# q and k of attention 0 handled by halves of the heads, and the first k and q of attention 1 turned with crossed copies from ScalarE

**Profile.** The page is one execution under the profiler, slowest core; times in us unless marked ns, Lnnn a source line. Parts: engine busy times, 40 slices in busy tenths (PEclk is TensorE's granted clock), DMA queues, the critical chain, the costliest instruction groups (busy, mean ns, idle before and its releaser), DMA issues.

```text
span 175.4 us, 2420 instructions; the slowest of 8 cores (173.9 to 175.4 us)
## 1 busy us (share of the span) xinstructions
PE 165.1 (94%) x777; PEld 125.6 (72%) x777; DVE 123.5 (70%) x292; ACT 93.9 (54%) x260; POOL 80.7 (46%) x74
## 2 busy tenths in 40 slices
PE   6999989999999999999999999999999999999950
PEld 2375879989996744775788888888888888784410
DVE  4398977958731799796679996789496755206693
ACT  2039848738711673506627455664959678911411
POOL 6833991593893000570000558299998651600000
PEclk9998888888876888888888888888888888888885
DMA  4888999800068760000000000000000000000000
GB/s 104 257 228 225 294 364 273 266 16 0 7 139 278 153 143 0 0 0 0 2 0 4 0 0 0 0 4 4 0 0 0 0 0 0 4 0 0 0 2 30
DMA packets 9548, 12.26 MB, mean 70 GB/s; under 512 B 1048, under 2 KB 7872, under 8 KB 9280
## 3 DMA queue, kind: packets, MB, share of 16 engines
q1 hardware_dynamic: 9392, 11.98, 24.4%
q10 hardware_dynamic: 144, 0.13, 0.2%
HBM read 11.95 MB, written 0.16 MB: 69 GB/s over the span
## 4 chain that ended last, share of the span: by engine, by line
PE 82%; DVE 10%; DMA 2%; ACT 2%; issue 1%; SPq 0%; DVEq 0%
PE sc L360 31%; PE work L360 24%; PE ov L360 13%; PE tp L364 10%; PE tp L360 3%; DMA first<-in_w_qk 2%; PE tp L529 1%; DVE stats L995 1%; ACT wide L728 1%; DVE stats L1178 0%; DVE mean L997 0%; DVE wide L1264 0%; DVE probs L1139 0%; DVE xattnT L1212 0%; ACT probs L945 0%
## 5 line engine op out<-in xcount | busy, mean ns | idle before, releaser
L1610 POOL TENSOR_TENSOR drive<-drive,wide 128x512 f32<-128x512 f32 x8 | 10.2, 1274 | 34.6 <-DVE drive L1123 34.6
L856 ACT ACTIVATE probs<-sc,neg_max 128x256 f32<-128x256 f32 x32 | 14.9, 472 | 19.3 <-DVE neg_max L1394 19.3
L360 PE MATMUL sc<-second,first 128*128 128x256 f32 x64 | 21.9, 455 | 0.0
L360 PE MATMUL sc<-w_o,inner 128*128 128x256 f32 x64 | 19.5, 437 | 0.0
L1603 POOL TENSOR_TENSOR drive<-du,wide 128x1024 f32<-128x1024 f32 x8 | 18.8, 2358 | 0.5
L1394 DVE TENSOR_REDUCE neg_max<-sc 128x2 f32<-128x512 f32 x16 | 10.9, 684 | 10.2 <-PE sc L360 10.2
L360 PE MATMUL work<-x3T,w_q 128*128 128x256 f32 x64 | 18.0, 436 | 0.0
L360 PE MATMUL ov<-first,v 128*128 128x256 f32 x56 | 17.1, 436 | 0.0
L360 PEld LDWEIGHTS work<-x3T,w_q 128*128 128x128 f32 x64 | 14.2, 223 | 2.6
L360 PE MATMUL work<-zeros 128*128 128x512 bf16 x46 | 14.3, 470 | 1.7 <-DVE zeros L1411 1.7
L360 PEld LDWEIGHTS sc<-second,first 128*128 128x128 f32 x64 | 12.6, 223 | 4.5 <-issue 2.5
(11 more groups left out here) (260 smaller groups left out, 362.6 us busy)
## 6 DMA issues: line engine op xcount, KB each, us to landing
w_q<-in_w_q SPq DMA_DIRECT2D x1, 2048.0 KB, 13.6
w_o<-in_w_o SPq DMA_DIRECT2D x1, 2048.0 KB, 19.6
wide<-rows_scratch SPq DMA_DIRECT2D x4, 512.0 KB, 9.3
wide<-rows_scratch SPq DMA_DIRECT2D x4, 256.0 KB, 10.1
first<-in_w_qk SPq DMA_DIRECT2D x2, 256.0 KB, 4.5
w_f<-in_w_f SPq DMA_DIRECT2D x2, 256.0 KB, 8.0
w_k<-in_w_k SPq DMA_DIRECT2D x1, 512.0 KB, 9.3
w_v<-in_w_v SPq DMA_DIRECT2D x1, 512.0 KB, 11.8
```

Of the source, the lines that this page charges most:

```text
L360: return pe.matmul(out_, lhsT, rhs, start=first, stop=last)
L856: ins = nc.scalar.activation(probs1[:, h % 3, t, :], bk.ap[:, t * T:(t + 1) * T], ACT.Exp, bias=neg_max1[:, h, t:t + 1], accum_out=sums1[: ...
L1610: g.tensor_tensor(st, st, c_rep[:, k, :, :], ALU.mult).then_inc(pool_step, 1)
```

**Old kernel.**

| | before |
|---|---|
| time, median of 3 runs | 177.33 us (177.32 to 177.53) |
| time of the profiled execution, and the span of its slowest core | 177.22 us, 175.4 us |
| spans of the 8 cores | 173.9 to 175.4 us |
| TensorE (PE) busy | 165.1 us, 94% |
| VectorE (DVE) busy | 123.5 us, 70% |
| ScalarE (ACT) busy | 93.9 us, 54% |
| GpSimd (POOL) busy | 80.7 us, 46% |
| share of the chain that ended last | PE 82%, DVE 10%, DMA 2%, ACT 2% |
| granted TensorE clock, mean | 0.81 to 0.82 of full |

**Reference program.**

```python
x = _layernorm(x + _L0_attn_ref(x, Wqkv, WO))            # 16 heads of 16, causal
x = _layernorm(x + _L0_xattn_ref(x, ctx, Wq, bq, Wk, bk))
x = _layernorm(x + _L0_ffn_ref(x, weight, bias))         # ternary weights
x = _layernorm(x + _L1_attn_ref(x, Wq, Wk, Wv, Wo))      # 16 heads of 128, 4 of k and v
x = _layernorm(x + _L1_xattn_ref(ctx, x, ...))           # convolution of ctx, scan over time
x = _layernorm(x + _L1_ffn_ref(x, ...))                  # float8
# attention 0
q, k, v = split(x @ Wqkv.T)                              # heads of 16
q = q * cos + rotate_half(q) * sin                       # k likewise
scores = q @ k.T / sqrt(16), causal; out = (softmax(scores) @ v) @ WO.T
# attention 1
q = q * cos + rotate_half(q) * sin; k likewise           # rotate_half swaps halves of 64
```

**Patch.** The loads, the projection, the turn and the split of q and k in attention 0 go by halves of the heads (8 heads of q and 8 of k, both row tiles) and no longer by row tiles. The weights come in two halves, the second after the table of cosines. The transposes of pairs 0 to 2 need the first half alone and stand ahead of the projections of the context and of the state-space input; the second half is split within the first heads. There are 3 filler matmuls where there were 7. The state-space input has another PSUM bank. The drain of pair 0 is shared by ScalarE and VectorE by partitions. In attention 1 ScalarE copies the halves of the first k and of the first q head crosswise out of PSUM, VectorE turns them with three operations, and the second q head has a bank of its own.

```diff
-WARM = {"loads": 8, "rope": 7, "rows": 1, "quant": 15, "ffn": 15, "end": 15, "float8": 10}
+WARM = {"loads": 8, "rope": 3, "rows": 1, "quant": 15, "ffn": 15, "end": 15, "float8": 10}
 WIDE = 4
-QK_T = {0: (3, 4), 1: (5, 6), 2: (7,)}
+QK_T = {0: 3, 2: 4, 3: 5, 4: 6, 5: 7}
...
-        qk_split = wide[:, 0, :].rearrange("p (t c h s d) -> p t c h s d", t=TT, c=2, h=H, s=SPLIT)
+        qk_split = wide[:, 0, :].rearrange("p (f c t h s d) -> p f c t h s d", f=2, c=2, t=TT, h=H // 2, s=SPLIT)
...
                load(f"qk_{k}", xT[:, k, :], dram["xT"][k * P:(k + 1) * P, :])
-                load(f"qk_{k}", w_qk0[:, k, :], dram["w_qk0"][k * P:(k + 1) * P, :])
+                load(f"qk_{k}", w_half(k, 0), dram_half(k, 0))
             load("early", early[:, :], dram["early"])
+            for k in range(KD):
+                load("qk_rest", w_half(k, 1), dram_half(k, 1))
...
-            def project_qk0(t):
-                for k in range(KD):
-                    pe.wait_ge(s_w[f"qk_{k}"], 32)
-                    ins = mm(sc[t].ap[:, :], xT[:, k, t * P:(t + 1) * P], w_qk0[:, k, :], k == 0, k == KD - 1)
-                ins.then_inc(sc[t].full, 1)
+            def project_qk0(f):
+                for t in range(TT):
+                    for k in range(KD):
+                        pe.wait_ge(s_w[f"qk_{k}"] if f == 0 else s_w["qk_rest"], 32)
+                        ins = mm(sc[f].ap[:, t * D:(t + 1) * D], xT[:, k, t * P:(t + 1) * P], w_half(k, f), k == 0, k == KD - 1)
+                ins.then_inc(sc[f].full, 1)
...
             keep_warm("loads")
-            for t in range(TT):
-                project_qk0(t)
+            for f in range(2):
+                project_qk0(f)
             pe.wait_ge(s_w["v"], 16)
             rows_out(ov, xT, w_v0).then_inc(ov.full, 1)
+
+            pe.wait_ge(s_w["early"], 16)
+            keep_warm("rope")
+            pe.wait_ge(split0, 2)
+            for p in range(3):
+                qk_transposes(p)
             ctx_qk()
             ssm_in()
-
-            pe.wait_ge(s_w["early"], 16)
-            keep_warm("rope")
-            pe.wait_ge(split0, 2 * TT)
-            for p in range(3):
-                qk_transposes(p)
             for s in range(H + LAG_V):
                 if s < H:
                     scores_a(s)
-                for p in QK_T.get(s, ()):
-                    qk_transposes(p)
+                if s in QK_T:
+                    if QK_T[s] == 4:
+                        pe.wait_ge(split0, 4)
+                    qk_transposes(QK_T[s])
                 if 0 <= s - LAG_T < H:
...
-            def high_a(t):
-                act.wait_ge(rot0, t + 1)
-                rot = qk_rot[:, t, :].rearrange("p (c h d) -> p c h d", c=2, d=DH0)
+            def high_a(f):
+                act.wait_ge(rot0, f + 1)
                 for c in range(2):
 
-                    dst = qk_split[:, t, c, :, 0:2, :] if c == 0 else qk_split[:, t, c, :, 0:3:2, :]
-                    src = rot[:, c, :, :].unsqueeze(2).to_broadcast([P, H, 2, DH0])
+                    dst = qk_split[:, f, c].rearrange("p t h s d -> p (t h) s d")
+                    dst = dst[:, :, 0:2, :] if c == 0 else dst[:, :, 0:3:2, :]
+                    src = qk_rot[:, f, c * T:(c + 1) * T].rearrange("p (n d) -> p n d", d=DH0).unsqueeze(2).to_broadcast([P, H, 2, DH0])
                     copy(dst.bitcast(F32R), src, DH0 ** -0.5 if c == 0 else 1.0).then_inc(high0, 1)
...
+            def swap_rows(bk, job, at):
+
+                act.wait_ge(bk.full, bk.filled(job))
+                lower = DH1 // 2
+                copy(rope_b[0:lower, at * T:(at + 1) * T], bk.ap[lower:P, 0:T])
+                copy(rope_b[lower:P, at * T:(at + 1) * T], bk.ap[0:lower, 0:T]).then_inc(swapped, 1)
+
             def out_drain(h):
                 drain(out_bank[h], f"out{h}", attn1T[:, h, :], out_bank[h].ap[:, 0:T])
 
 
             act.preload_act_table_set("natural_log_exp_and_others")
             high_a(0)
+            drain(ov, "v", v0[:, :, 0:DH0], ov.ap[:, :].rearrange("p (n d) -> p n d", d=DH0))
+            qkT_drain(0)
+            qkT_drain(2)
             high_a(1)
             act.wait_ge(s_w["late"], 16)
-            act.wait_ge(sc[2].full, sc[2].filled("ssm_in"))
-            copy(conv_in[:, :, DC - 1:], sc[2].ap[:, :].rearrange("p (e t) -> p e t", e=EH), half[:, 1:2]).then_inc(time_scaled, 1)
-            drain(ov, "v", v0[:, :, 0:DH0], ov.ap[:, :].rearrange("p (n d) -> p n d", d=DH0))
-            ctx_bias()
-            for p in (0, 2):
-                qkT_drain(p)
+            act.wait_ge(work[1].full, work[1].filled("ssm_in"))
+            copy(conv_in[:, :, DC - 1:], work[1].ap[:, :].rearrange("p (e t) -> p e t", e=EH), half[:, 1:2]).then_inc(time_scaled, 1)
             for s in range(H + LAG_T):
                 if s >= LAG_T and (s - LAG_T) % 2 == 0:
                     drain_a(s - LAG_T)
                 if s < H:
                     exp_a(s)
-                if s < 2:
-                    qkT_drain(2 * s + 4)
+                if s == 0:
+                    ctx_bias()
+                if s in (2, 4):
+                    qkT_drain(QK_T[s])
...
+            swap_rows(ov, "k0", 0)
+            swap_rows(work[0], "q0", 1)
             decays(3)
...
+            def rope_first(f):
+                bk = sc[f]
+                dve.wait_ge(bk.full, bk.filled(f"qk{f}"))
+                v.tensor_tensor(rope_a[:, f, 0, :].rearrange("p (t n d) -> p t n d", t=TT, d=DH0),
+                                bk.ap[:, :].rearrange("p (t n d) -> p t n d", t=TT, d=DH0),
+                                rope0[:, :, 0, :].unsqueeze(2).to_broadcast([P, TT, H, DH0]), ALU.mult).then_inc(dve_step, 1)
                 steps.next()
+
+            def rope_rest(f):
+                bk, job = sc[f], f"qk{f}"
+                src = bk.ap[:, :].rearrange("p (t n r d) -> p t n r d", t=TT, r=2, d=DH0 // 2)
+                dst = rope_a[:, f, 1, :].rearrange("p (t n r d) -> p t n r d", t=TT, r=2, d=DH0 // 2)
+                tab = rope0[:, :, 1, :].rearrange("p t (r d) -> p t r d", r=2)
                 for r in range(2):
-                    ins = v.tensor_tensor(dst[:, 1, :, r, :], src[:, :, 1 - r, :],
-                                          tab[:, 1, r, :].unsqueeze(1).to_broadcast(shape), ALU.mult)
+                    ins = v.tensor_tensor(dst[:, :, :, r, :], src[:, :, :, 1 - r, :],
+                                          tab[:, :, r, :].unsqueeze(2).to_broadcast([P, TT, H, DH0 // 2]), ALU.mult)
                     if r == 0:
                         ins.then_inc(dve_step, 1)
                         steps.next()
                 ins.then_inc(bk.free, 1)
                 dve.wait_ge(bk.free, bk.after(job))
-                v.tensor_tensor(qk_rot[:, t, :], rope_a[:, t, 0, :], rope_a[:, t, 1, :], ALU.add).then_inc(rot0, 1)
-
-            def low_0(t):
-
-                rot = qk_rot[:, t, :].rearrange("p (c h d) -> p c h d", c=2, d=DH0)
-
-                for c in range(1 if t == 0 else 2):
-                    dve.wait_ge(high0, 2 * t + c + 1)
+                dve.wait_ge(dve_step, steps.n)
+                by_kind = [rope_a[:, f, j, :].rearrange("p (t c n) -> p t c n", t=TT, c=2) for j in range(2)]
+                v.tensor_tensor(qk_rot[:, f, :].rearrange("p (c t n) -> p t c n", c=2, t=TT), by_kind[0], by_kind[1], ALU.add).then_inc(rot0, 1)
+
+            def low_0(f):
+
+                for c in range(2 if f == 0 else 1):
+                    dve.wait_ge(high0, 2 * f + c + 1)
+                    rot = qk_rot[:, f, c * T:(c + 1) * T].rearrange("p (n d) -> p n d", d=DH0)
+                    split = qk_split[:, f, c].rearrange("p t h s d -> p (t h) s d")
                     for s in range(2):
-                        row, of = ((2 + s, 0), (2 * s + 1, 0))[c]
                         ins = v.scalar_tensor_tensor(
-                            qk_split[:, t, c, :, row, :].bitcast(F32R), rot[:, c, :, :], DH0 ** -0.5 if c == 0 else 1.0,
-                            qk_split[:, t, c, :, of, :], ALU.mult, ALU.subtract)
+                            split[:, :, 2 + s if c == 0 else 2 * s + 1, :].bitcast(F32R), rot, DH0 ** -0.5 if c == 0 else 1.0,
+                            split[:, :, 0, :], ALU.mult, ALU.subtract)
...
+            def rope_swapped(bk, job, tab, dst, at):
+
+                dve.wait_ge(swapped, at + 1)
+                src, crossed = bk.ap[:, 0:T], rope_b[:, at * T:(at + 1) * T]
+                v.tensor_tensor(crossed, crossed, rope1[:, tab + 1, :], ALU.mult).then_inc(dve_step, 1)
+                steps.next()
+                v.tensor_tensor(src, src, rope1[:, tab, :], ALU.mult).then_inc(dve_step, 1)
+                dve.wait_ge(dve_step, steps.next())
+                v.tensor_tensor(dst, src, crossed, ALU.add).then_inc(bk.free, 1)
+                turns.append((bk.free, bk.after(job)))
...
-            for t in range(TT):
-                rope_0(t)
+            rope_first(0)
+            rope_rest(0)
```

(86 more changed lines are left out.)

20 lines of the change are left out of this document (5 added, 15 removed).

**Predicted.** TensorE, busy 94% of the span, bounds the end; VectorE's turn and split bound the start of attention 0. Gain 1.05 there, less 0.2 and 0.1, 0 in attention 1: about 0.8, so 176.5 us, range 175.4 to 177.4.

**Effect.** Run time went down by 1.8%.

| | before | after |
|---|---|---|
| time of the first comparison, median | 177.45 us (10 runs) | 178.0 us (10 runs): 173.6 to 174.7 us in five, 181.3 to 182.8 us in five |
| ratio, from the five shorter runs | | 0.982, 95% interval 0.980 to 0.984 |
| profiled execution, span of its slowest core | 177.22 us, 175.4 us | 174.59 us, 172.8 us |
| TensorE busy | 165.1 us, 94% | 155.3 us, 90% |
| mean granted TensorE clock of the cores | 0.81 to 0.82 | 0.87 to 0.89 |

In five of its ten runs the changed kernel took 181.3 to 182.8 us, as one or two pairs of cores needed 178 to 181 us at a mean clock of 0.81 to 0.82; the ratio leaves these slow runs out, and the median of all ten, 178.0 us, holds them. The kernel before took 177.2 to 177.7 us in all ten. So the gain of the ratio is there in every second run only, and over all ten runs there is none.

A forecast was written before the change was run, and what follows sets the result against it.

The forecast's parts named there:

- The same clock before and after: Whole kernel: not stated in the prediction; its sum took every duration at 0.81 and the same clock after the change.
- VectorE through at 12.9 us, first scores at 16.5, a gain of 1.05 us: Before attention 0's heads: VectorE done 2.6 us sooner; with transposes 1.5 and projections 2.1, scores at 16.5 against 17.55.
- 0.2 + 0.1 us given back in the heads: Behind the first scores: later state-space input and convolution cost 0.2 us, second turn and drains in first heads 0.1.
- Attention 1 counts 0, as TensorE is busy to 76.5 whatever VectorE does: Attention 1: crossed copies shorten VectorE's path about 0.5 us a head, but TensorE's q projections last to 76.5; gain 0.
- The late convolution as the strongest way to a slower kernel: Head 4: convolution stops ScalarE's gate exponential, u comes at 36.3, time 179.0 us; chance of slower in all 0.13.

**Why the prediction was wrong.**

**The main cause of the measured gain is the clock of TensorE, not the work.** In the first comparison the kernel before ran at 0.81 of full from about 12 us on and the changed kernel, on most cores, from about 72 us on. The clock alone is worth 4.2 to 4.9 us: cores of the kernel before took 174.2 us where it fell at 12 us, and 169.8 to 170.0 us in later comparisons on two chips where it fell at 71; on one of these chips two cores fell early and took 174.8 us against 169.8. The changed work costs 1.7 to 1.9 us at the later fall, each measured on one chip: 171.5 and 171.7 us against 169.8 for the kernel before. The difference of the two, some 2.3 to 3.2 us, is what the first comparison shows as 174.2 against 171.6 us. At one and the same clock the change is slower by about 1%, in both comparisons in which the whole change was set beside the kernel before. I forecast 176.5 us (range 175.4 to 177.4) and a gain of 0.8 us; the five shorter runs, 173.6 to 174.7 us, lie below the range and the other five, 181.3 to 182.8 us, above it.

**Where both kernels fall early, which is what the forecast took for granted, the loss is the largest.** The cores of the changed kernel that fell to 0.81 at the start took 180.2 us in the first comparison (12 cores) and 181.4 to 181.5 us later, against 174.2 to 174.8 us for the kernel before: 6 to 7 us more, in place of 0.8 us less. (These cores of the changed kernel ran beside others at a higher clock, while in the first comparison all eight cores of the kernel before were low together, so the size is less certain than the sign.)

Point by point:

- *The same clock before and after.* This step failed first, and it was not even said: the sum took every duration at 0.81 and the same clock after the change. The Trainium skill has the 0.81 in TensorE: Matmul & The Clock Gate, Part 1: a peak-current limit of 13/16, 81.2%, of 2.4 GHz, once three cores of a die run dense matmuls. The rows agree with the level (0.81). The page has it act on a whole die; here one execution, of the changed kernel with its weights loaded whole, showed cores 4 and 5 at a mean of 0.81, 6 and 7 of the same die at 0.88, and the measurement decides.
- *VectorE through at 12.9 us, first scores at 16.5, a gain of 1.05 us.* The direction was right, and the number came out near by misses that cancel. Measured were 13.3 and 16.30, a gain of 1.25 us. VectorE's first turn started at 7.87 and not at 8.31 us (over the cores it is 7.66 to 9.75), but then VectorE stood for 1.32 us until the second half was projected, as TensorE waited 1.41 us for its weights; that wait is in no term of the sum. From the transposes to the scores TensorE needed 2.85 us, not 3.6, since it ran at the full clock. At the full clock in both kernels the first scores came 1.4 us sooner (medians of eight cores).
- *0.2 + 0.1 us given back in the heads.* This term was mis-sized, and it turns the sign. At full clock a lead of 1.45 us at head 0 was a lag of 1.15 us at the last values: 2.6 us given back. VectorE's and ScalarE's work on the second half of the heads was not saved but moved in between the heads, where TensorE waits for it: 1.4 us for ScalarE's bias copies, 1.9 us around the drains of pairs 4 and 6, where the heads as before hold 1.4 us of waits for VectorE's drains. TensorE's idle time in the heads went from 1.60 to 3.75 us. With the new attention 0 alone, and attention 1 as before, cores took 171.4 against 170.0 us at the same clock. Moving the energy matmuls one head later took the 1.4 us wait out and put one of 2.6 us for VectorE's low part in its place (173.3 us against 171.5).
- *Attention 1 counts 0, as TensorE is busy to 76.5 whatever VectorE does.* This failed at both clocks. The crossed copies lengthen VectorE's path: its product now reads both operands from SBUF and took 1.79 us in place of 0.43 while GpSimd's product ran. At full clock TensorE then waits 1.2 us for VectorE behind the q projections. With GpSimd's product held back VectorE's took 0.41 us, and cores took 170.4 in place of 171.7 us. With the crossed copies alone, in the kernel before, the loss was 0.5 us (170.5 against 170.0). At 0.81, the clock of the forecast, both products of the path were held up (2.46 and 1.77 us) in the one execution traced, of the changed kernel with its weights loaded whole. TensorE waited 2.51 us and ran on at a granted clock of 0.50 for some 3.4 us; holding GpSimd's product back gave 176.1 in place of 181.4 us. By SBUF — State Buffer, Who interferes with whom, in the Trainium skill, VectorE and GpSimd share a pair of SBUF ports under an exclusive lock, and a VectorE instruction with two SBUF inputs contends with a GpSimd instruction that reads SBUF; the 1.79 and 0.41 us agree with it.
- *The late convolution as the strongest way to a slower kernel.* u was ready at 35.5 in place of 33.9 us on the slowest cores, and no wait of TensorE for it shows. It was not the mechanism.

What stays open: what decides whether the clock falls at 12 us. In the first comparison the kernel before fell there on all cores of its profile and took 177.2 to 177.7 us in ten runs, while 38 of 44 pairs of cores of the changed kernel (11 executions) did not fall there. In the later comparisons, on two chips, 1 pair in 84 of the kernel before did, against 6 in 44 of the changed one. All kernels with the new attention 0 together had 16 in 148 there, those with attention 0 as before 1 in 100. So the kernel has a part, in opposite directions in the two cases, and so has something that differed between the comparisons, the chip or its state; it can't be said that the change keeps the clock up. A pause of 1.4 us put into the first projections of the kernel before went with more early falls (8 pairs in 24 against none in 32). Taken out of the changed kernel, it left 5 pairs in 24 falling early, on a chip where the changed kernel itself was not run.

**What to carry to other kernels.**

Compare two traces only after reading the granted clock of each core: this change gained 2% in the better half of one comparison and lost 1% in two others, and medians of core spans at one clock part the clock from the work. Report the runs in which cores fall early as well: here they decide the median. Work moved out of a start-up wait into a loop is free only if the engine that does it has time there; sum the waits of the bounding engine over the first turns of the loop. An operation that gets its second operand from SBUF in place of PSUM can come to wait until GpSimd's operation is over (1.79 in place of 0.41 us here).

**What was not expected of the hardware.**

- The three clock levels are sharp in the spans, 163, 170 and 174 to 175 us for the kernel before, and one execution can hold all three, by pairs of cores: 164.5 to 168.1, 171.3 to 171.7 and 179.9 us in the changed kernel with its weights loaded whole.
- VectorE's product of two SBUF tiles (128x256) took 0.41 to 0.43 us alone and 1.77 to 2.46 us once GpSimd's 2.3 to 2.6 us product had begun; the 5.12 us of two GpSimd products fell to 4.67 us when it was out of their way.
- The collision costs most when the clock is low: 5.3 us (181.4 against 176.1 us) on cores at a mean clock of 0.81, 1.3 us at 0.88. TensorE idles 2.51 us for it there and then runs at 0.50 for some 3.4 us, on both cores of which a trace exists.
